# Softmax denominators in two sums of four key tiles, with one of the additions on VectorE

### What does this kernel compute?

```python
qkv = qkv.reshape(Ba, Na, NUM_HEADS, 3 * HEAD_DIM).transpose(0, 2, 3, 1)   # Ba = B*4 areas, Na = 1024
q, k, v = (qkv[:, :, :HEAD_DIM], qkv[:, :, HEAD_DIM:2 * HEAD_DIM], qkv[:, :, 2 * HEAD_DIM:])
attn = jnp.einsum('bhdn,bhdm->bhnm', q, k) * scale
attn = jax.nn.softmax(attn, axis=-1)
out = jnp.einsum('bhdm,bhnm->bhdn', v, attn)
...
x = x + _L0_conv_ref(_gn(x), ...)      # attention + 7x7 depthwise convolution of v, projected
x = x + _L1_conv_ref(_gn(x), ...)      # deformable convolution
```

### Which lines change?

The exponentials of a half go into two sums of four tiles, in place of 3, 3 and 2. GpSimd adds the first sum whole; of the second, VectorE makes the first addition (tiles 4 and 5) in turn 6 of the half, after the maxima of that turn, and GpSimd the two that are left. A new semaphore orders them. The last unit keeps all its additions on VectorE; its second half hands the 4 last tiles to TensorE one by one, where there were 2.

```diff
-SUM_OF = (3, 3, 2)
+SUM_OF = (4, 4)
+BEGIN_AT = 6
...
+            ADDS_P = ADDS - 1
...
-            DEN_ALL = NM * CH * DENS + 1
+            DEN_ALL = NM * CH * DENS + SUM_OF[-1] - 1
...
+                        elif g == DENS - 1 and x == 2:
+                            gp.wait_ge(s_addb, m * CH + c + 1)
                         else:
-                            gp.wait_ge(s_add, (m * CH + c) * ADDS + ADD_OF[y % NT + x] - 1)
+                            gp.wait_ge(s_add, (m * CH + c) * ADDS_P + ADD_OF[y % NT + x] - 1 - (g == DENS - 1))
...
-                                for x in range(1, SUM_OF[g]):
+                                for x in range(1 + (g == DENS - 1), SUM_OF[g]):
                                     add(m, c, g, x)
...
-                        if old < (NM - 1) * STEPS:
-                            act.wait_ge(s_add, half * ADDS + ADD_OF[y])
+                        if old < (NM - 1) * STEPS and GROUP_OF[y][0] == DENS - 1 and GROUP_OF[y][1] < 2:
+                            act.wait_ge(s_addb, half + 1)
+                        elif old < (NM - 1) * STEPS:
+                            act.wait_ge(s_add, half * ADDS_P + ADD_OF[y] - (GROUP_OF[y][0] == DENS - 1))
...
+                    def begin_last_group(half):
+                        q = half * DENS + DENS - 1
+                        first = half * NT + NT - SUM_OF[-1]
+                        total = psum[:, q % SUM_BUFS, :, :].rearrange("p h n -> p (h n)")
+                        part = [pr[:, (first + x) % RP, :, :].rearrange("p h n -> p (h n)") for x in range(2)]
+                        dve.wait_ge(s_e, (first + 2) * HQ)
+                        if q >= SUM_BUFS:
+                            dve.wait_ge(s_den, q - SUM_BUFS + 1)
+                        dve.tensor_tensor(total, part[0], part[1], ALU.add).then_inc(s_addb, 1)
...
                             for u, n in pairs[1:]:
                                 max_pair(u, n)
+                            half, y = divmod(m * TURNS + k, NT)
+                            if y == BEGIN_AT and half < (NM - 1) * CH:
+                                begin_last_group(half)
...
-                    denominators(NM - 1, 1, 0, DENS + 1)
+                    denominators(NM - 1, 1, 0, DENS - 1 + SUM_OF[-1])
```

More of the change, by code:

```diff
@@ L336, in build @@
             s_rd, s_add, s_addv = sem("s_recip_done"), sem("s_added"), sem("s_added_last_unit")
+            s_addb = sem("s_last_group_begun")
             s_den, s_dn, s_rc = sem("s_den"), sem("s_den_turned"), sem("s_recip")
@@ L1077, in denominators @@
                         sums = [(psum[:, ((m * CH + c) * DENS + g) % SUM_BUFS, :, :], s_add,
-                                 (m * CH + c) * ADDS + sum(SUM_OF[:g + 1]) - g - 1) for g in range(DENS)]
+                                 (m * CH + c) * ADDS_P + (ADDS_P, SUM_OF[0] - 1)[g < DENS - 1]) for g in range(DENS)]
                         if m == NM - 1:
-                            sums = [(total, s_addv, n - m * CH * ADDS) for total, _, n in sums]
+                            sums = [(total, s_addv, c * ADDS + sum(SUM_OF[:g + 1]) - g - 1)
+                                    for g, (total, _, _) in enumerate(sums)]
                             if c:
```

### Where does the old version spend its time?

How to read it: one execution, slowest core, us unless ns; L and a number is a source line. 1 busy time by engine, 2 the same in 40 slices (tenths; PEclk the granted TensorE clock), 3 DMA queues, 4 the chain that set the end, 5 groups by cost and what they waited for, 6 DMA issues and landing times. The chain is left out here.

```text
span 930.1 us, 15241 instructions; the slowest of 8 cores (908.7 to 930.1 us)
## 1 busy us (share of the span) xinstructions
PE 755.9 (81%) x5772; PEld 318.9 (34%) x5772; DVE 612.8 (66%) x945; ACT 511.9 (55%) x924; POOL 601.6 (65%) x277
## 2 busy tenths in 40 slices
PE   1697999999999999999998995874076766878576
PEld 0253333333343333433334322342043333434233
DVE  6598777777677777777663653622376866677665
ACT  1353567877787777878667775231233434344332
POOL 1660788999999999999999104410655655666550
PEclk8798999999999999999999997977588989789789
DMA  7345267768567795676976589069999999799891
GB/s 232 136 114 160 91 193 201 228 232 228 202 195 219 232 233 211 190 209 218 231 244 205 160 247 327 2 161 257 312 328 323 295 320 334 244 326 316 287 321 44
DMA packets 67040, 209.49 MB, mean 225 GB/s; under 512 B 8204, under 2 KB 25996, under 8 KB 56600
## 3 DMA queue, kind: packets, MB, share of 16 engines
q1 hardware_dynamic: 46232, 133.02, 47.5%
q0 software_dynamic: 20736, 75.51, 24.7%
HBM read 178.07 MB, written 30.30 MB: 224 GB/s over the span
## 5 line engine op out<-in xcount | busy, mean ns | idle before, releaser
L821 DVE TENSOR_REDUCE nmx<-ring 128x2 f32<-128x1024 f32 x256 | 301.2, 1218 | 112.6 <-PE ring L1033 112.6
L787 ACT ACTIVATE probs<-ring 128x512 f32<-128x512 f32 x512 | 314.6, 708 | 56.8 <-PE ring L1055 52.1
L649 POOL TENSOR_TENSOR psum<-probs 128x2048 f32<-128x2048 f32 x42 | 216.0, 5144 | 51.1 <-ACT probs L787 51.1
L1415 POOL DMA_INDIRECT arena<-gather_table,idc x144 | 153.0, 1062 | 142.2 <-DVE sm L1498 61.3
L1532 PE MATMUL pac<-smt,wds 128*128 128x512 f32 x288 | 149.3, 667 | 24.0 <-ACT smt L1430 17.7
L649 POOL TENSOR_TENSOR psum<-psum,probs 128x2048 f32<-128x2048 f32 x28 | 157.2, 5614 | 5.1 <-POOL psum L649 4.2
L1055 PE MATMUL ring<-q_stack,k_stack 98*128 98x512 f16 x512 | 136.8, 387 | 3.4 <-DVE nmx L821 3.3
L1430 ACT COPY smt<-ptr 128x512 f32<-128x512 f32 x72 | 42.0, 584 | 147.8 <-PE ptr L1544 71.8
L1069 PE MATMUL acc<-probs,v_odd_pairs 128*32 128x512 f32 x896 | 120.6, 610 | 0.0
L1484 DVE SCALAR_TENSOR_TENSOR arena<-arena,wtc 128x256 f32<-128x256 f32 x144 | 64.2, 481 | 83.0 <-ACT arena L1440 55.7
L1544 PE MATMUL ptr<-cst,sm 128*128 128x128 f32 x288 | 47.5, 295 | 75.0 <-DVE sm L1498 38.6
(11 more groups left out here) (189 smaller groups left out, 606.2 us busy)
## 6 DMA issues: line engine op xcount, KB each, us to landing
toep<-toe SPq DMA_DIRECT2D x64, 1024.0 KB, 6.1
gather_table<-pix SPq DMA_DIRECT2D x16, 512.0 KB, 9.0
q_stack<-queries_keys SPq DMA_DIRECT2D x24, 256.0 KB, 8.5
k_stack<-queries_keys SPq DMA_DIRECT2D x24, 256.0 KB, 10.5
probs<-xr SPq DMA_DIRECT2D x4, 1024.0 KB, 11.8
queries_keys<-qk_high SPq DMA_DIRECT2D x8, 512.0 KB, 7.9
queries_keys<-qk_low SPq DMA_DIRECT2D x8, 512.0 KB, 8.6
conv_of_values<-conv_out SPq DMA_DIRECT2D x16, 256.0 KB, 7.1
```

The costliest lines, as they stand in the source:

```text
L649: gp.tensor_tensor(total, part[0] if x == 1 else total, part[x], ALU.add).then_inc(s_add, 1)
L787: act.activation(pr[:, (m * STEPS + k) % RP, h, :], ring[:, S_BANK[m, n] % RING_BANKS, :], ACT.Exp, scale=1.0 / WS ** 2).then_inc(s_e, 1)
L821: dve.tensor_reduce(nmx[:, g, :, c].rearrange("p (h t) -> p h t", t=NT)[:, h:h + 2, t], ring[:, b:b + 2, :], AX.X, ALU.max, negate=True).t ...
L1415: gp.indirect_dma_start(gat[:, r, :, :].rearrange("p q c -> p (q c)"), None, tab, bass.IndirectOffsetOnAxis(ap=idc[:, e, u:u + 1], axis=0) ...
```

### How fast was the old version?

| What | Before |
|---|---|
| time, median of 3 runs | 933.75 us (926.23 to 934.48) |
| the profiled execution: time / span of its slowest core | 931.85 / 930.1 us |
| attention (about 97 to 555 us of the span): busy in 161 to 393 us | TensorE 230.10 of 232 us, GpSimd 220.17, ScalarE 179.75, VectorE 173.29 |
| TensorE's granted clock in that stretch | 1.00 |
| GpSimd's additions: `psum<-probs` x42 / `psum<-psum,probs` x28 | 216.0 us / 157.2 us |
| VectorE's maxima `nmx<-ring` x256 | 301.2 us, 1218 ns each |

### Did it help?

New time over old: 1.0558, so slower.

The changed kernel takes 980.94 us (median of 4 runs, 977.47 to 989.7), against 934.12 us for the kernel before (4 runs): a ratio of 1.0558, 95% interval 1.0499 to 1.0616 (the two medians alone give 980.94/934.12 = 1.050). It is slower, by 47 us between the medians; 935 us and no change were forecast.

A forecast was written before the change was run, and what follows sets the result against it. TensorE was taken as the limit in the first seven units (busy 57.54 of 58 us), GpSimd close behind. The sum was 933.75 - 13.4 + 14 + 1, about 935 us, no change, range 922 to 949 us.

The forecast's parts named there:

- 1 us at the end: End of the last unit: one denominator product more, about 1 us added.
- VectorE's addition delays the maxima, and TensorE waits: First seven units: next maxima about 1 us late, TensorE soon waits; 1 us per half charged, 14 us in all.
- GpSimd's wait for VectorE's addition: Each half: GpSimd keeps five additions, its last two waiting for the two last tiles; no time was charged.
- TensorE saves 0.96 us per half: Fourteen halves of the first seven units: one column sum less each, 0.96 us off TensorE, 13.4 us in all.
- GpSimd's room would hold the gain to some 10 us: First seven units: about 0.7 us of room per half on GpSimd limits the gain, even without VectorE's charge.
- The strongest way to the other side: VectorE's addition takes 3.29 us, GpSimd has no room, halves grow 1 us or more: about 950 us; slower, chance 0.25.

### Why was the prediction wrong?

The step that failed is the sum itself: it had no term for the place of GpSimd's division. The forecast was 935 us, no change, from three terms (13.4 us saved on TensorE, 14 us lost to VectorE's addition, 1 us at the end). It counted how many additions GpSimd keeps, and not what stands behind them in its order.

**The main cause.** The loop divides "after the first sum", and the first sum grew from two additions to three. The division therefore came one addition of about 5.5 us later, and the DMA queue, whose program has the store of the quotient ahead of the convolution's loads and of the next unit's rows of maxima, stood for it: 81.2 us in four units against 21.1 us. In these four units the second of the two rows went out 0.9 to 5.7 us after it was ready, where 0.3 us had passed before, and landed after 6.6 to 8.8 us, where it had needed 3.7 to 5.2 us. TensorE waited 3.5 to 6.2 us at the start of each unit, and behind such a wait it ran at the lower clock for a while (granted clock 0.71 in the 5.9 us behind one of 3.5 us). The kernel before takes 58.4 us from one unit's rows to the next unit's, the changed kernel 66.7 us. With only the division moved back, a unit took 61.4 us; with only the store moved two turns later, and the division left in its new place, 60.7 us; with both, 60.3 us. The kernel before with nothing but its division moved one addition later took 63.0 us. So the place of the division brings 4.7 us per unit alone, and taking the queue's wait for it out gives back 6.4 of the 8.3 us.

**VectorE's addition delays the maxima, and TensorE waits: right in kind, and near in size once the queue is out of the way.** The forecast charged 1 us per half. With the division earlier and the store later, TensorE's waits for the maxima were 9.1 us in four units of one core and had been 0.7 us: 1.05 us more per half (on three other cores they were 10.1 to 10.3 us). When the addition was made to run into GpSimd's additions and took 4.76 us, these waits grew to 2.79 to 2.95 us per half.

**GpSimd's wait for VectorE's addition was put at nothing.** The forecast left GpSimd its five additions and did not price that it now waits for VectorE in the middle of them. In the changed kernel this wait is 49.3 us in all, and it goes with a division that is later still than by its place: with VectorE's addition cut to 64 columns, which also shortened a GpSimd addition, a unit of the changed kernel took 62.4 us and not 66.7 us. With the division earlier and the store later, TensorE waited 3.3 us in four units, 0.4 us per half, for GpSimd's sums; in the kernel before it did not. All its idle time there grew by 1.6 us per half.

**TensorE saves 0.96 us per half: right in kind, too large.** At full clock it is busy 1.3 us less per unit, 0.67 us per half. The products with ones alone fell from 23.9 to 17.0 us in four units, 0.86 us per half. With the queue out of the way, the idle time and this saving give 2 x (1.6 - 0.67) = 1.9 us per unit, about 13 us in seven units. How much of it is VectorE's and how much GpSimd's stays open. The 1 us that the forecast charged for one more product at the end of the attention was not separated.

**GpSimd's room would hold the gain to some 10 us: not tested.** There was no gain to hold. GpSimd's work did not grow (55.2 us per unit before, 55.0 us with the division earlier and the store later), but there it waited 4.8 us per unit for VectorE's addition and never for exponentials; beside that wait it had no pause.

**The strongest way to the other side** was named as VectorE's addition at 3.29 us with no room on GpSimd, about 950 us. The measured time is beyond it. The addition took 2.28 us in the median and 5.60 us at the longest, and it did add to the loss; the larger part came through the division and the queue, which this rival did not have.

### What carries over to other kernels?

When a change regroups work in an in-order program, list what else the loop hangs on the group's end: an instruction placed "after the first group" moves with the group's size, and what waits for it can be a queue whose later entries are needed on the critical path. In a DMA queue, a store that waits for a computation holds every load behind it; put stores behind the loads that the next stage starts with, and compare the queue's waits before and after. Where an engine works without a gap, look for the transfers that land just ahead of their use: in the kernel before, the row landed at 207.25 + 4.7 = 211.95 us and was first used at 213.08 us, so there was about 1 us to lose.

### What did the runs show of the hardware?

In the kernel before, a transfer of 8 KB landed after 4.7 us when the queue's last megabyte had gone out 1.85 us ahead of it. In the changed kernel, with 256 KB and a megabyte gone out within 1.5 us ahead of it, it landed after 8.8 us in one unit and after 6.6 to 6.8 us in the next three; with the store moved behind it, after 3.4 to 3.6 us.

VectorE's addition of two SBUF tiles took 2.28 us where GpSimd paused, and 4.76 us in the median where it was made to start while GpSimd was adding. Cut to 64 columns it took 0.22 us in the median, but 5.89 us at the longest: that one began 0.6 us after an addition of GpSimd and ended 1.05 us behind its end, so even a small one can wait for a whole instruction of GpSimd:

```profile
L925 DVE TENSOR_TENSOR psum<-probs x14: 214/216/5887, 119.8 to 504.8; 128x64 f32<-128x64 f32 x14
```

In the run with VectorE's addition cut, GpSimd's addition with the same tile as both inputs took 3.60 us after a wait, against 4.54 us after a wait with two different ones.
